# Eight experts for 20 of 49 tiles during the relations stage, the other 29 after the choice

## The diff under test

While relations runs, PE and ACT take the first 20 tiles, in five groups of four, through all eight experts as soon as their sums are there, and ACT stores each expert's result to a DRAM table `ys`. The normalised rows go to `xn_table`, the residual plus beta back to `x_moved`. `rec` has 29 places. Tiles 0 to 19 use places 9 to 28; once a group has been normalised its places are loaded with tiles 29 to 48. The row buffers change from three of 32 columns to one of 48, from whose two ends the even and the odd tiles are filled; 16 columns are common. Inverse roots are computed by integer and multiply steps on DVE, for two tiles at a time. After the choice, the stored tiles are read back for the two experts and weighted on DVE; the other 29 go through PE. DVE's chain of closing steps is shorter, and GpSimd adds biases.

```diff
+G, GROUPS = 4, 5
+DONE, TAIL = G * GROUPS, NT - G * GROUPS
...
+def inverse_root(chain, dve, var, v, h, i, r):
...
+    chain(dve.tensor_scalar(v, var, EPS, None, ALU.add))
+    chain(dve.tensor_scalar(h, v, -0.5, None, ALU.mult))
+    chain(dve.tensor_scalar(i, v.bitcast(I32), 1, None, ALU.arith_shift_right))
+    chain(dve.tensor_scalar(r.bitcast(I32), i, -1.0, float(0x5F3759DF), ALU.mult, ALU.add))
+    for n in range(3):
+        chain(dve.tensor_tensor(v, r, r, ALU.mult))
+        chain(dve.tensor_tensor(v, v, h, ALU.mult))
+        chain(dve.scalar_tensor_tensor(r, v, 1.5, r, ALU.add, ALU.mult))
...
 def relations(p: Program):
...
-    BUFFERS = 3
+    PAIRS, SHARED = NT // 2, WIN // 2
+    WIDTH = 2 * WIN - SHARED
...
-        rows = [sb(f"rel_rows{b}", [P, WIN, D], F32) for b in range(BUFFERS)]
+        rows = sb("rel_rows", [P, WIDTH, D], F32)
...
+        def column(u, j):
+            return WIDTH - 1 - j if u else j
...
                 def gather(s):
+                    if s == 0:
+                        pool.wait_ge(summed, t + 1)
+                        p.alone(pool)
+                    if s == 1:
+                        pool.wait_ge(cleared, 2)
+                    if AT1[s] == SHARED:
+                        pool.wait_ge(summed, t + 2)
+                        p.alone(pool)
                     for j in range(AT1[s], AT1[s] + COLS1[s]):
...
+        @block.tensor
...
+            def group(g, last=False):
+                for e in range(E1):
+                    for f in range(F):
+                        into(g, e, f)
+                        if e >= 1:
+                            outof(g, e - 1, f)
+                if not last:
+                    turn(g + 1)
+                for j in range(G):
+                    outof(g, E1 - 1, j)
...
         @block.scalar
...
+            def evacuate(g, e, j):
+                m, b = e * G + j, e % 2 * G + j
+                act.wait_ge(stored[b], 16)
+                act.sem_inc(stored[b], -16)
+                act.wait_ge(made, 1)
+                act.sem_inc(made, -1)
+                act.activation(y[:, b, :], p.bank[5 + m % 3][:, 0:D], ACT.Copy).then_inc(kept, 1)
+                act.wait_ge(kept, 1)
+                act.sem_inc(kept, -1)
+                act.sem_inc(taken, 1)
+                act.dma_start(ys[e, bass.ds(g * G + j, 1)].rearrange("o q d -> (o q) d"), y[:, b, :]).then_inc(stored[b], 16)
...
         @block.vector
...
+                x = tile_row(p, slot)
+                chain_m(dve.tensor_tensor(x, total, x, ALU.add))
+                dve.sem_inc(summed, 1)
+                chain_m(dve.bn_stats(stats[:], x))
+                chain_m(dve.bn_aggr(mo[:, u, 0:2], stats[:]))
+                chain_m.back(STEPS)
+                if not tail:
+                    dve.wait_ge(x3_out[u], 16)
+                    dve.sem_inc(x3_out[u], -16)
+                    dve.tensor_tensor(x3b[u][:], x, beta[:], ALU.add).then_inc(x3b_ready, 1)
+
+            def spread_of(i, t, n):
+                inverse_root(chain_p, dve, mo[:, :, 1], root[:, 0, :], root[:, 1, :], root_i[:], root[:, 2, :])
+                chain_p(dve.tensor_tensor(mo[:, 0:n, 2], root[:, 2, 0:n], valid[:, bass.ds(t, n)], ALU.mult))
+                chain_p(dve.scalar_tensor_tensor(mo[:, :, 3], mo[:, :, 0], -1.0, mo[:, :, 2], ALU.mult, ALU.mult))
+                chain_p(dve.tensor_copy(p.ms[:, bass.ds(t, n), :], mo[:, 0:n, :]))
+                chain_p.back(PAIR_STEPS)
+                dve.sem_inc(x3_done, 1)
...
 def choose_two(p: Program):
-            pe.wait_ge(weight_ready, 1)
-            for t in range(NT):
+            for t in range(TAIL):
                 for k in range(KD):
...
 def feed_forward(p: Program):
+    TAILS = [(s, min(s + G, TAIL)) for s in range(0, TAIL, G)]
...
+            for b, (kind, g) in enumerate(BATCHES):
+                if kind == "done":
+                    s = b % 2
+                    if b >= 2:
+                        sp.wait_ge(finished, units(b - 1))
+                    for n, e in enumerate(experts):
+                        sp.dma_start(ye[s][n][:], ys[bass.ds(e, 1), g].rearrange("o q j d -> (o q) j d")).then_inc(loaded[s], 16)
+                    sp.dma_start(xd[s][:], xns[g]).then_inc(loaded[s], 16)
+                    sp.dma_start(x3[s][:], moved[:, g * G:(g + 1) * G, :]).then_inc(loaded[s], 16)
...
         @block.vector
...
+                for j in range(n):
+                    if kind == "done":
+                        dve.wait_ge(based, loads_of(b) + j + 1)
+                        ins = dve.scalar_tensor_tensor(y[s][:, j, :], ye[s][0][:, j, :], p.two_w[:, 0:1], xd[s][:, j, :], ALU.mult, ALU.add)
+                    else:
+                        dve.wait_ge(tail_based, TAILS[g][0] + j + 1)
+                        dve.wait_ge(made, g * G + j + 1)
+                        dve.tensor_tensor(y[s][:, j, :], p.bank[4 + j][:, 0:D], xg[:, TAILS[g][0] + j, :], ALU.add).then_inc(taken, 1)
...
```

More of the change, by code:

```diff
@@ L1394, in tile @@
                         for j in range(JCOL):
-                            pool.indirect_dma_start(out=rows[b][:, j, :], out_offset=None, in_=p.transformed[:],
+                            pool.indirect_dma_start(out=rows[:, column(u, j), :], out_offset=None, in_=p.transformed[:],
                                                     in_offset=bass.IndirectOffsetOnAxis(ap=t_idx_i[:, j:j + 1], axis=0))\
@@ L1399, in tile, with _, turn, into @@
                         p.alone(pool)
-            in_rounds(pool, tile)
+            with pool.Fori(0, PAIRS) as i:
+                for u in range(2):
+                    tile(i, u, 2 * i + u)
+            tile(PAIRS, 0, 2 * PAIRS)
+        @block.tensor
+        def _(pe):
+            pe.wait_ge(b1_in, 16)
+            pe.transpose(p.bank[1][:, 0:E1 * F], b1_rows[:], p.ident[0:E1 * F, 0:E1 * F]).then_inc(b1_turned, 1)
+            pe.wait_ge(b1_ready, 1)
+            def turn(g):
+                pe.wait_ge(xn_ready, g + 1)
+                at_least(pe, copied, g)
+                for k in range(KD):
+                    for j in range(G):
+                        ins = pe.transpose(p.bank[1 + k][:, j * P:(j + 1) * P], xn[:, j, k * P:(k + 1) * P], p.ident[:])
+                ins.then_inc(turned, 1)
+            def into(g, e, f):
+                n = e * F + f
+                if n == 0:
+                    pe.wait_ge(copied, g + 1)
+                if n == LOCAL // 2 and isinstance(g, int) and g == 0:
+                    pe.wait_ge(w_in[1], 16 * E1)
+                at_least(pe, gelued, g * LOCAL + n - 1)
+                for k in range(KD):
+                    ins = pe.matmul(p.bank[3 + n % 2][:], w1[:, e, k, f * P:(f + 1) * P], xt[:, k, :], start=(k == 0), stop=(k == KD - 1))
+                ins.then_inc(hidden, 1)
+            def outof(g, e, j):
+                m = e * G + j
+                if j == 0:
+                    pe.wait_ge(gelued, g * LOCAL + (e + 1) * F)
+                at_least(pe, taken, g * LOCAL + m - ((2, 2, 5)[m] if m < 3 else 3) + 1)
+                for f in range(F):
+                    ins = pe.matmul(p.bank[5 + m % 3][:, 0:D], ht[:, e % 2 * F + f, j * P:(j + 1) * P], w2[:, e * F + f, :],
+                                    start=(f == 0), stop=(f == F - 1))
+                ins.then_inc(made, 1)
+            def group(g, last=False):
+                for e in range(E1):
+                    for f in range(F):
+                        into(g, e, f)
[3 more added lines that the diff above has]
+                    turn(g + 1)
+                for j in range(G):
+                    outof(g, E1 - 1, j)
+            turn(0)
+            pe.wait_ge(w_in[0], 16 * E1)
+            group(0)
+            with pe.Fori(1, GROUPS - 1) as g:
+                group(g)
+            group(GROUPS - 1, True)
@@ L1403, in _ @@
         @block.scalar
         def _(act):
[L1405 to L1416, removed]
@@ L1418, in _ @@
-            in_rounds(act, tile)
+            act.activation(rows[:, COLS1[0]:WIDTH // 2, :].rearrange("q j (m c) -> q (j m) c", c=P),
+                           spread(p.ones[:], 1, [P, (WIDTH // 2 - COLS1[0]) * KD, P]), ACT.Copy, scale=0.0).then_inc(cleared, 1)
+            act.wait_ge(b1_turned, 1)
+            act.activation(b1[:], p.bank[1][:, 0:E1 * F], ACT.Copy).then_inc(b1_ready, 1)
+            act.wait_ge(b1_ready, 1)
+            ys = p.ys.rearrange("e (t q) d -> e t q d", q=P)
+            xns = p.xn_table.rearrange("(g j q) d -> g q j d", q=P, j=G)
@@ new lines, in copies, with gelu @@
+            def copies(g):
+                act.wait_ge(turned, 1)
+                act.sem_inc(turned, -1)
+                for k in range(KD):
+                    ins = act.activation(xt[:, k, :], p.bank[1 + k][:], ACT.Copy, accum_out=p.sums[:, bass.ds(g * KD + k, 1)])
+                ins.then_inc(copied, 1)
+            def gelu(g, e, f):
+                n = e * F + f
+                act.wait_ge(hidden, 1)
```

(178 more changed lines are left out.)

389 lines of the change are left out of this document (182 added, 207 removed).

## The program it belongs to

```python
    x = x + _L1_gnn_ref(_layernorm(x, axis=-1), L1_gnn_weight, edge_weight1, src, dst, edge_type_16)
    x = x + _L1_ffn_ref(_layernorm(x, axis=-1)[None], ...)[0]

# _L1_gnn_ref, "relations": 16 weights of 256x256
        transformed = jnp.einsum('ni,rio->rno', h, weight)
        msg = transformed[rel_type, src] * norm
        out = jax.ops.segment_sum(msg, dst, num_segments=h.shape[0])

# _L1_ffn_ref: 8 experts of 256 -> 512 -> 256, B = 1
        logits = jnp.mean(x, axis=1) @ Wr + br
        ...
        top_w, top_i = jax.lax.top_k(rw_tok, K)          # K = 2
        top_w = jax.nn.softmax(top_w, axis=-1)
        h = jax.nn.gelu(jnp.einsum('nd,edf->enf', xf, W1) + b1[:, None, :], approximate=False)
        y = jnp.einsum('enf,efd->end', h, W2) + b2[:, None, :]
        ...
        out = jnp.einsum('ne,end->nd', w_dense, y).reshape(B, S, D)
        out = _layer_norm(out + x, gamma, beta)
```

## The kernel as it stood

| what | value |
|---|---|
| profiled execution's own time | 4057.63 us |
| its span | 4055.9 us, 33493 instructions |
| PE busy | 2189.6 us (54%) |
| DVE busy | 1743.4 us (43%) |
| ACT busy | 731.0 us (18%) |
| GpSimd (POOL) busy | 1768.5 us (44%) |
| 2900 to 3400 us, relations: PE / DVE / ACT / POOL busy | 0 / 218.91 / 4.35 / 336.43 of 500 us, DMA share 0.33 |
| 3600 to 3650 us, choice: PE busy, granted clock | 27.63 of 50 us, 0.50 |
| 3700 to 4000 us, experts: PE / DVE / ACT / POOL busy | 292.01 / 142.62 / 102.01 / 36.01 of 300 us, granted clock 1.00 |

### Its profile

One profiled execution on the slowest core, in us unless ns is written; L12 is line 12 of the kernel. 1 busy time (PEld: TensorE's weight loads), 2 busy tenths in 40 slices (PEclk: granted clock), 3 DMA queues, 4 the chain that ended last, 5 costly groups with the idle time before them and its releaser, 6 DMA issues. The chain is left out here.

```text
span 4055.9 us, 33493 instructions
## 1 busy us (share of the span) xinstructions
PE 2189.6 (54%) x7603; PEld 1373.1 (34%) x7603; DVE 1743.4 (43%) x3840; ACT 731.0 (18%) x1458; POOL 1768.5 (44%) x1827
## 2 busy tenths in 40 slices
PE   2546888888888877766669950000000000049996
PEld 2434554545444544443335520000000000045665
DVE  4665444444345444443344023444334434333454
ACT  1312222222222222222212320000000000003331
POOL 4475343434434443444441026666666667500111
PEclk7867898888888888887779975555555555559998
DMA  5643333333333333333332243233333333200000
GB/s 159 165 129 92 102 109 109 114 101 108 111 106 109 111 109 99 103 102 103 105 107 76 83 164 94 85 96 91 88 94 93 93 89 105 79 27 6 16 17 26
DMA packets 195917, 382.68 MB, mean 94 GB/s; under 512 B 46330, under 2 KB 88786, under 8 KB 195858
## 3 DMA queue, kind: packets, MB, share of 16 engines
q0 software_dynamic: 84736, 232.41, 20.9%
q1 hardware_dynamic: 111122, 149.64, 10.7%
HBM read 252.14 MB, written 129.75 MB: 94 GB/s over the span
## 5 line engine op out<-in xcount | busy, mean ns | idle before, releaser
L805 POOL DMA_INDIRECT gat_rows<-h_table,idx x799 | 789.0, 988 | 1073.3 <-DVEq L1225 820.8
L1373 POOL DMA_INDIRECT rel_rows<-transformed,rel_idx x799 | 757.3, 948 | 376.5 <-issue 300.3
L1049 PE MATMUL bank<-tr_wr,tr_xt 128*128 128x512 f32 x1568 | 790.8, 642 | 237.0 <-ACT tr_xt L869 129.3
L1542 PE MATMUL bank<-weight,rec 128*128 128x1 f32 x196 | 42.0, 352 | 1195.5 <-DVE weight L1568 1195.5
L1049 PEld LDWEIGHTS bank<-tr_wr,tr_xt 128*128 128x128 f32 x1568 | 313.6, 205 | 562.3 <-issue 407.4
L1014 PE MATMUL bank<-mo_xt,mo_w 128*128 128x256 f32 (+1 forms) x1600 | 458.9, 408 | 76.9 <-issue 59.9
L1448 DVE SCALAR_TENSOR_TENSOR bank<-rel_rows,rel_now,bank 128x256 f32<-128x256 f32 x823 | 403.0, 490 | 223.6 <-DVE bank L1448 151.6
L1204 DVE TENSOR_TENSOR gat_rows<-gat_rows 128x1024 f32<-128x1024 f32 (+1 forms) x169 | 254.5, 1530 | 462.6 <-DVEq L1195 432.3
L1542 PEld LDWEIGHTS bank<-weight,rec 128*128 128x128 f32 x196 | 41.9, 333 | 1196.4 <-DVE weight L1568 1196.4
L898 ACT ACTIVATE tr_row<-bank 128x512 f32<-128x512 f32 x392 | 232.9, 597 | 1066.5 <-PE bank L1049 509.9
L1032 PE MATMUL bank<-mo_w,mo_ht 128*128 128x256 f32 x1568 | 393.3, 395 | 45.6 <-issue 45.2
(11 more groups left out here) (276 smaller groups left out, 1976.7 us busy)
## 6 DMA issues: line engine op xcount, KB each, us to landing
transformed<-tr_row SPq DMA_DIRECT2D x392, 256.0 KB
gat_rows<-h_table,idx POOLq DMA_INDIRECT x799
rel_rows<-transformed,rel_idx POOLq DMA_INDIRECT x799
h_table<-hrow SPq DMA_DIRECT2D x49, 132.0 KB, 2.2
records<-xa SPq DMA_DIRECT2D x49, 132.0 KB
rec<-x_moved SPq DMA_DIRECT2D x1, 6272.0 KB
x_moved<-tr_x SPq DMA_DIRECT2D x24, 256.0 KB
tr_wr<-L_gnn_weight SPq DMA_DIRECT2D x2, 2048.0 KB
```

Of the source, the lines that this page charges most:

```text
L805: pool.indirect_dma_start(out=rows[:, column(u, j), :], out_offset=None, in_=p.h_table[:], in_offset=bass.IndirectOffsetOnAxis(ap=idx[u][: ...
L1049: ins = pe.matmul(p.bank[6 + c % 2][:], xt2[:, k, u * P:(u + 1) * P], wr[:, k, m * CW:(m + 1) * CW], start=(k == 0), stop=(k == KD - 1))
L1373: pool.indirect_dma_start(out=rows[b][:, j, :], out_offset=None, in_=p.transformed[:], in_offset=bass.IndirectOffsetOnAxis(ap=idx[b][:, j: ...
```

## Forecast, written ahead of the run

The prediction took PE to bound the kernel after relations, with moved experts fitting into PE's idle time during relations. Its terms, 149 + 20 + 15 - 25 = 159 us less, gave 3900 us, between 3855 and 3970.

## Measured

Run time went up by 1.2%.

The kernel after the change takes 4105.47 us (median of 8 runs, 4094.19 to 4119.04) against 4054.84 us for the kernel before (8 runs beside them): ratio 1.0121, 95% interval 1.0102 to 1.0139. It is slower by 1.2%, where 3900 us were forecast. The profiled execution has a span of 4110.3 us, 54.4 us more than before.

What follows compares the result with a forecast made beforehand.

Steps and rivals of the forecast that it cites:

- 570 us: In relations: eight experts for five groups, about 4 times 27.8 us plus copies each, fitting into over 1100 us of PE idling.
- way to a slower kernel: In relations: DVE behind gathers at 1.4 us a column, halved buffering stops GpSimd, contention; about 4100 us, slower given 0.05.
- Behind the gathers the forecast was 184 us less: After relations: 149 us from fewer PE groups, 20 us from router sum and root, 15 us from the end.
- A group on PE: After the choice: four tiles through two experts cost 29.77 us; five fewer groups save 149 us.
- the sum for the router: On PE before the choice: 42.0 us falls to about 25 us, 17 us less, plus some 3 us for root and reciprocal.
- the end after the last PE product: At the kernel's end: 35 us falls to about 20 us, 15 us less, with a one-tile last batch and fewer passes.
- 25 us more for DVE's added steps and the row buffer: In relations: tiny chained operations, one more pass and two buffers sharing 16 columns give back 25 us.

## Afterwards

### Why the prediction was wrong

**The main cause.** When GpSimd has issued some 14 to 18 gathers without a break, one each 1.25 us, PE in most cases falls to one instruction, weight load or matmul, each 1.40 us, until shortly after the run ends. A matmul that elsewhere follows the last after 0.21 to 0.43 us (at the full clock) then follows after 2.80 us. These starts were seen in the kernel with half the signals between PE and ACT; in the kernel after the change PE's records don't show them one by one, but ACT's waits for 4 and for 8 matmuls, up to 11.1 and 21.7 us, come close to 4 and 8 times 2.80 us, and PE starts 7.2 instructions for each of the first twelve gathers of a run and 0.8 for each from the 17th on. The five groups of experts were put into just that stage. They took 1312 us from the first transpose to the last product, not 570 us. With all eight experts left out of the stage, and the rest of the change kept, the kernel took 3901.0 us (ratio to before 0.9621, 0.9586 to 0.9656), against 4105.5 us: the experts, meant to be free, cost 204 us. With only 8 gathers for each tile and all 1960 matmuls kept, the groups took 125 to 135 us each in place of 204 to 332 us.

**The step that failed.** The prediction said that PE idles through more than 1100 us of relations, so that the moved work, some 570 us, fits there even at a lower clock; its sum has no term for it. That term was 204 us. Idle time was read as capacity. The 570 us came from products timed after relations, when no gather runs. The clock alone was allowed for. The mean granted clock was indeed 0.74 there, part of the time at 1.2 GHz (0.50) and part at 2.4 (1.00), but half the clock can't stretch 0.43 us to 2.80 us, and with 8 gathers a tile, where none of PE's starts shows the step of 1.40 us, it was 0.95. The kernel before had a sign of it. Its DVE sum, 490 ns of work, stood idle 151.6 us waiting for the instruction just before it, in steps of about 1.4 us a column for stretches, in the same stage. The prediction used 1.4 us a column only for DVE, in its way to a slower kernel, and did not ask whether another engine would go at that pace.

**How the lateness reached the end.** PE was off the path in relations only as long as it was ahead. SBUF had 29 places for the 49 result tiles, and each group had to be normalised before its 4 places could be loaded again. Two groups came so late that DVE had no place for its next tile, and GpSimd, which can be no more than about a tile ahead of DVE, waited 36.6 and 87.9 us. In all, the stretch of gathers was 163 us longer than with the experts left out, where the longest such wait was 17.2 us; the rest is in smaller waits. And PE's last expert product in the stage came 61 us after the last gather; from the last gather to the end it took 36 us longer than with the experts left out.

**What was right.** Behind the gathers the forecast was 184 us less; with the experts left out it was 197 us less (523.7 to 326.3 us), and with them 161 us less. A group on PE cost 29.87 us (29.77 us before), and there were five fewer; the sum for the router fell from 42.0 to 24.4 us; the end after the last PE product on the chain fell from 35 to 21 us. In relations the forecast was 25 us more for DVE's added steps and the row buffer; without experts it was 45 us more. The forecast of 3900 us is the time of the kernel whose experts take no time, which ran in 3901.0 us; that it is so close is partly luck, since the 13 us too few behind the gathers and the 20 us too few in relations nearly cancel.

**What did not explain it.** The prediction's way to a slower kernel (DVE falls behind the gathers in every tile, and the halved row buffers stop GpSimd) named about 4100 us, and the time came out there, but by another way. Sharing 16 of 48 columns in place of three row buffers, put into the kernel before alone, gave 4036.99 us, ratio 0.9962 (0.9941 to 0.9982). DVE's sum was hardly slower than before (235.0 us idle before its 823 instructions, 223.6 us before the change), and GpSimd's long waits are for places, not for columns. Leaving out all stores of the experts' results and ACT's waits for them left the groups at 203 to 327 us and the time at 4073.48 us (one run).

**What the handshakes do.** Half the signals between PE and ACT, with the same matmuls and four banks for hidden columns in place of two, gave ratio 0.9910 (0.9894 to 0.9927) to the kernel before on its chip, so by the two ratios about 2% faster than the change as made. But each wait of ACT was then twice as long (21.8 and 38.7 us at most, where 11.1 and 21.7 us were), so there is no fixed delay for a signal. Of the two long waits of GpSimd for places one is gone and one of 39.1 us is left. Why it helps wasn't isolated: perhaps PE, which can run further ahead of ACT with four hidden banks, loses less at the edges of a slow stretch.

**What stays open.** What it is in a long run of gathers that slows PE and DVE to one instruction in 1.40 us. It isn't DMA traffic as such, since the share of busy DMA was 0.37 with 8 gathers a tile and 0.33 with all of them. Nor is it the rate of the gathers alone, since PE goes at full pace beside the first twelve of a run. A run with all 799 gathers and breaks put between them wasn't made; it would show whether that gives the time back. The number of gathers isn't fixed either: with the experts left out, 61 of 103 DVE starts from the 33rd gather of a run on come 1.37 to 1.43 us after the one before, and 63 of 1176 before it. That looks like something that fills up, sooner when more instructions run, but no run shows what. Instructions that move no data are held too: in the kernel with half the signals a step of GpSimd's sequencer that only checks a register (L1382, SEQ_ASSERT) takes 18 ns at the median and 711 ns at most, and from 2747 to 2757 us, in one of its slow stretches, the sequencer's steps start 1.40 us apart. And every run on record carries a profiler's span, so whether the recording of the instructions itself takes part wasn't tested.

The Trainium skill, page "SBUF — State Buffer", section "Who interferes with whom", says that PE and ACT never wait on anyone and that a DMA never contends with a compute engine. It speaks of SBUF's ports, and the 2.80 us for a matmul show that PE can be held up all the same, by a way that needn't be those ports. The Trainium skill, page "Perfetto Trace Analysis", section "Summary: the profiler window per engine type", says that TensorE's reported end is an estimate. The trace agrees: after the change, 4 hidden matmuls are recorded as ended at 2727.3 us and the GELU that waits for them starts at 2754.0 us:

```profile
2725.40 1.88 PE L1492 MATMUL bank<-ex_xt,ex_w 128*128 128x512 f32 x4
...
2753.98 0.69 ACT L1561 ACTIVATE ex_ht<-bank,ex_b 128x512 f32<-128x512 f32 x1 [10.83 <-ACTq L1560]
```

### What to carry to other kernels

An idle engine is free time only if it would run at its usual speed in that stage: take the price of moved work from a row of the same stage, or put a few instructions of it there and read their spacing before the whole is moved. Where another engine already shows instructions that wait 0.9 us for the one just before, suspect that the stage is slow for PE too, and leave slack in every buffer that the moved work must release. And when work off the path gives buffers back to the path, its latest finish belongs into the sum.

### What the runs showed of the hardware

PE's weight loads and matmuls and DVE's instructions can fall into one common step of 1.40 us while GpSimd issues gathers each 1.25 us. With PE at work beside them it begins, in most runs, only after some 14 to 18 gathers without a break; runs of 8 never showed it on PE. In the kernel with half the signals between PE and ACT one such stretch began between 2738 and 2741 us on both engines, 20 us after the run of gathers had begun (at 2718.7 us), and ended on both at 2760 to 2761 us, about 5 us after GpSimd had issued the last gather (at 2755.4 us) before a pause. PE's records show such a stretch as gaps put down to `issue`, or, when PE soon has to wait, only as matmuls that look finished and a consumer that goes on much later, 27 us in the case shown above; the second looks like a slow consumer and is not.
